# Row-half input layer, the first spectral filter moved into ScalarE's gelu, most high-part roundings on VectorE, bias banks shared out, passes written out

### What is the reference?

```python
# x: (16, 32, 96, 96) float32; _gn is a group norm over 16 groups of two channels
x = x + _L0_conv_ref(_gn(x), ...)      # 9x9 convolution, 32 -> 32 channels, Gaussian taps, + bias
x = x + _L1_conv_ref(_gn(x), ...)
# _L1_conv_ref(x, ...):
x  = conv1x1(x, w_in) + b_in                       # 32 -> 64 channels, the input layer
xp = 8x8 patches of x
f  = rfft2(xp) * fft1                              # first spectral filter
y  = gelu(concat(f.real, f.imag))                  # exact gelu
xp = irfft2(complex(y) * fft2)                     # second spectral filter
x  = depthwise 7x7 (x, w_dw) + b_dw, then gelu
x  = conv1x1(x, w_out) + b_out                     # 64 -> 32 channels
```

### Which lines change?

The input layer's stationary and moving operands are cut to 64 rows: each position pair becomes two matmuls, one on rows 0 to 63 and one on rows 64 to 127, each with half as many moving columns (128 for 256), into four banks per trip, three trips in a pass at steps 10, 13 and 16. VectorE adds the bias in eight of the twelve banks; for four, ScalarE copies and GpSimd adds the bias. `scale_spectrum` on VectorE is gone: ScalarE's gelu reads PSUM, with fft1 as its per-partition scale, one instruction for each of a group's four channels. VectorE rounds the eight inner blocks of an image to high parts and ScalarE the four outer ones. The weights of the convolution in the steps change, steps are taken in pairs from 24 and not from 20, the preparation of chunks follows the tables NORMAL, LEAN and MIX, and all passes of all engines are written out.

```diff
+WIN_TRIPS = (10, 13, 16)
+WIN_POS = PAIRS // 2
-CONV_WEIGHT = [20 if n == 0 else 3 if n < DFT_STEP else 16 if n < IDFT_STEP else 14 if n < DW_STEP
+CONV_WEIGHT = [20 if n == 0 else 5 if n < 10 else 6 if n < DFT_STEP else 16 if n < IDFT_STEP else 14 if n < DW_STEP
                else 10 if n < DFT_STEP + GROUPS else 12 for n in range(STEPS)]
 def taken(n, conv):
-    if not conv or n < IDFT_STEP:
+    if not conv or n < DW_STEP:
         return (n,)
     return () if n % 2 else (n, n + 1)
+def settled(n):
+    return n if n < DW_STEP else n | 1
+NORMAL = {a: settled(FINISH[a]) for a in range(ACCS) if (a + AHEAD) % PARTS == 0}
+LEAN = {a: settled(FINISH[a] + 1) for a in NORMAL}
+MIX = {a: settled(LEAN[a] + 1) for a in NORMAL}
...
-        win = sb("win", [P, C2, BANDS])
+        win = sb("win", [P, C2, 2])
-        two_ps = [ps("two_ps0"), ps("two_ps1")]
+        two = ctx.enter_context(nc.psum_tensor("two_ps", [P, 1024], F32))
+        two_ps = [two[:, 0:512], two[:, 512:1024]]
+        LENT = [(r, bank) for r in range(len(WIN_TRIPS) - 1) for bank in (1, 3)]
...
 # GpSimd
+                    for r in (win_trips(n) if spectral else ()):
+                        for k, (t, bank) in enumerate(LENT):
+                            if t == r:
+                                pool.wait_ge(win_copied, len(LENT) * last + k + 1)
+                                to, _ = win_bank(r, bank)
+                                pool.tensor_tensor(to, to, win_bias(), ALU.add).then_inc(win_biased, 1)
-            with pool.Fori(1, B - 1) as it:
+            for it in range(1, B - 1):
                 one_pass(it, True, True, True)
 # ScalarE
             def gelu_spectrum(last, m):
-                    act.wait_ge(scaled, 2 * GROUPS * last + 2 * (m + 1))
-                    nc.scalar.activation(spectrum[0:NFR, m % YRING], spectrum[0:NFR, m % YRING], ACT.Gelu).then_inc(gelu1, 1)
+                    act.wait_ge(dft_done, GROUPS * last + m + 1)
+                    if m >= YRING:
+                        act.wait_ge(idft_done, GROUPS * last + m - YRING + 1)
+                    for c in range(GC):
+                        nc.scalar.activation(spectrum[0:NFR, m % YRING, c].rearrange("f (n p) -> f p n", p=2),
+                                             two[0:NFR].rearrange("f (p n) -> f p n", p=2)[:, :, NPOS * c:NPOS * (c + 1)],
+                                             ACT.Gelu, scale=fft1_col[0:NFR, GC * m + c:GC * m + c + 1]).then_inc(gelu1, 1)
...
+                    for r in (win_trips(n) if spectral else ()):
+                        for bank in (b for t, b in LENT if t == r):
+                            act.wait_ge(win_done, NWIN * last + 4 * r + bank + 1)
+                            to, product = win_bank(r, bank)
+                            nc.scalar.activation(to, product, ACT.Copy).then_inc(win_copied, 1)
...
                     for i, a in ahead(it, n, conv, prep):
-                        split_high(i, a, isinstance(i, int) and i == 0 and a < PARTS)
+                        if a % PARTS < POOL_PARTS:
+                            split_high(i, a, i == 0 and a < PARTS)
 # VectorE
+            def transforms(it, n, conv, prep):
+                for i, a in ahead(it, n, conv, prep):
+                    if a % PARTS >= POOL_PARTS:
+                        transform(i, a)
+                        wait_xt(dve, i, a)
+                        if i or a >= PARTS:
+                            dve.wait_ge(conv_done, ACCS * i + a + 1 - PARTS)
+                        v.tensor_copy(x_hi[:, a % PARTS, :, PAD9:PAD9 + W], xt[:, a % 2, :, :]).then_inc(hi_inner, 1)
-            def scale_spectrum(last, m):
...
+                    for r in (win_trips(n) if spectral else ()):
+                        for bank in range(4):
+                            if (r, bank) not in LENT:
+                                dve.wait_ge(win_done, NWIN * last + 4 * r + bank + 1)
+                                to, product = win_bank(r, bank)
+                                v.tensor_tensor(to, product, win_bias(), ALU.add).then_inc(win_ready, 1)
...
 # TensorE, forward
-                        pe.wait_ge(scaled, 2 * GROUPS * last + 2 * m)
+                        pe.wait_ge(gelu1, GC * (GROUPS * last + m))
 # TensorE, the input layer
-                        for t in (2 * w, 2 * w + 1):
-                            j = t % PAIRS
-                            done = mm(win_ps[w % 4][:, BANDS * C2 * (t % 2):BANDS * C2 * (t % 2 + 1)],
-                                      xbn[:, r, 2 * j:2 * j + 2, :].rearrange("p a n -> p (a n)"),
-                                      win[:, :, :].rearrange("p o q -> p (o q)"), start=True, stop=True)
+                        for third in range(2):
+                            for t in range(WIN_POS):
+                                j = WIN_POS * third + t
+                                for h in range(2):
+                                    rows = slice(PX * h, PX * (h + 1))
+                                    done = mm(win_ps[2 * third + h][:, P * t:P * (t + 1)],
+                                              xbn[rows, r, 2 * j:2 * j + 2, :].rearrange("p a n -> p (a n)"),
+                                              win[rows].rearrange("p o q -> p (o q)"), start=True, stop=True)
...
```

More of the change, by code:

```diff
@@ L72 @@
 STEPS = 40
-WIN_STEP, DFT_STEP, IDFT_STEP, DW_STEP = 9, 18, 20, 24
+WIN_TRIPS = (10, 13, 16)
+WIN_POS = PAIRS // 2
+DFT_STEP, IDFT_STEP, DW_STEP = 18, 20, 24
 XBN_STEP = 6
@@ L90, in taken @@
 def taken(n, conv):
-    if not conv or n < IDFT_STEP:
+    if not conv or n < DW_STEP:
         return (n,)
     return () if n % 2 else (n, n + 1)
+def settled(n):
+    return n if n < DW_STEP else n | 1
 FINISH = {a: n for n in range(STEPS) for a in finished(n)}
+NORMAL = {a: settled(FINISH[a]) for a in range(ACCS) if (a + AHEAD) % PARTS == 0}
+LEAN = {a: settled(FINISH[a] + 1) for a in NORMAL}
+MIX = {a: settled(LEAN[a] + 1) for a in NORMAL}
 SPLIT = []
 for _a in range(ACCS):
-    SPLIT.append(min(STEPS - 1, max([FINISH[_a] + (1 if (_a + AHEAD) % PARTS else 3), *SPLIT[-1:]])))
+    SPLIT.append(min(STEPS - 1, max([settled(FINISH[_a] + (3 if _a in NORMAL else 1)), *SPLIT[-1:]])))
 assert PARTS * (CHUNKS - 1) - AHEAD in [a for n in range(STATS_STEP + 8) for a in finished(n)]
@@ L193, in build @@
         leaned, mixed, xt_pool, xt_dve = sem("leaned"), sem("mixed"), sem("xt_pool"), sem("xt_dve")
-        hi_ready, lo_ready = sem("hi_ready"), sem("lo_ready")
+        hi_outer, hi_inner, lo_ready = sem("hi_outer"), sem("hi_inner"), sem("lo_ready")
         conv_done, x1_ready = sem("conv_done"), sem("x1_ready")
@@ L197, in build @@
         xbn_ready = sem("xbn_ready")
-        win_done, win_ready = sem("win_done"), sem("win_ready")
+        win_done, win_ready, win_copied, win_biased = sem("win_done"), sem("win_ready"), sem("win_copied"), sem("win_biased")
         dft_done, idft_done = sem("dft_done"), sem("idft_done")
         z_even, z_odd = sem("z_even"), sem("z_odd")
-        scaled, gelu1, weighted = sem("scaled"), sem("gelu1"), sem("weighted")
+        gelu1, weighted = sem("gelu1"), sem("weighted")
         side_ready = [sem(f"side_ready{i}") for i in range(ZPAIRS)]
@@ L206, in build @@
         stored = sem("stored")
-        NWIN = BR * PAIRS // 2
+        NWIN = 4 * len(WIN_TRIPS)
+        LENT = [(r, bank) for r in range(len(WIN_TRIPS) - 1) for bank in (1, 3)]
+        DVE_BANKS = [4 * r - sum(t < r for t, _ in LENT) for r in range(len(WIN_TRIPS) + 1)]
         X1_ADDS = CHUNKS * ADDS[-1]
@@ L224, in wait_xt, with win_bank, win_bias, high @@
                 engine.wait_ge(xt_dve, DVE_PARTS * (CHUNKS * i + s) + j - POOL_PARTS + 1)
-        def win_units(n):
-            return range(n - WIN_STEP, n - WIN_STEP + 1) if 0 <= n - WIN_STEP < NWIN else range(0)
+        def win_bank(r, bank):
+            third, h = divmod(bank, 2)
+            at = PAIRS * r + WIN_POS * third
+            return (patches[:, :, :].rearrange("p o (q t) -> p o q t", q=BANDS)[:, :, 2 * h:2 * h + 2, at:at + WIN_POS],
+                    win_ps[bank][:, 0:P * WIN_POS].rearrange("p (t o q) -> p o q t", t=WIN_POS, o=C2))
+        def win_bias():
+            return bin_row[:, :].unsqueeze(2).unsqueeze(3).broadcast_to([P, C2, 2, WIN_POS])
+        def high(a):
+            return hi_outer if a % PARTS < POOL_PARTS else hi_inner
+        def win_trips(n):
+            return [r for r, step in enumerate(WIN_TRIPS) if step == n]
         def halo_parts(m, c):
@@ L250, in ahead, with new_chunks @@
             return [t for a in range(ACCS) if conv and SPLIT[a] == n for t in target(it, a, prep)]
-        def new_chunks(it, n, conv, prep):
-            return [(i, t // PARTS) for a in range(ACCS) if conv and FINISH[a] == n for i, t in target(it, a, prep) if t % PARTS == 0]
+        def new_chunks(steps, it, n, conv, prep):
+            return [(i, t // PARTS) for a in steps if conv and steps[a] == n for i, t in target(it, a, prep)]
```

(84 more changed lines are left out.)

### What did one profiled run look like?

The page is one execution under the profiler, slowest core; times in us unless marked ns, Lnnn a source line. Parts: engine busy times, 40 slices in busy tenths (PEclk is TensorE's granted clock), DMA queues, the critical chain, the costliest instruction groups (busy, mean ns, idle before and its releaser), DMA issues.

```text
span 1793.9 us, 39590 instructions
## 1 busy us (share of the span) xinstructions
PE 1674.5 (93%) x14208; PEld 1448.4 (81%) x14208; DVE 1185.2 (66%) x2826; ACT 850.8 (47%) x1963; POOL 622.8 (35%) x683
## 2 busy tenths in 40 slices
PE   0789999999999999999999999999999999999996
PEld 0778888889788888978888888888978888888855
DVE  7758486684857658485775848668485765848472
ACT  3216435363544626445362653536354462645564
POOL 4234243242433424243341424324243342424121
PEclk9899999999999999999999999999999999999989
DMA  7222322334232333422333232233423233322222
GB/s 133 36 44 68 73 67 61 68 87 80 61 71 60 77 67 79 84 59 60 65 79 78 68 73 65 63 69 86 80 62 72 61 74 67 79 55 64 57 72 68
DMA packets 219802, 125.28 MB, mean 70 GB/s; under 512 B 118744, under 2 KB 217432, under 8 KB 217432
## 3 DMA queue, kind: packets, MB, share of 16 engines
q1 hardware_dynamic: 219608, 122.76, 31.5%
HBM read 23.59 MB, written 18.87 MB: 24 GB/s over the span
## 4 chain that ended last, share of the span: by engine, by line
PE 31%; issue 29%; POOL 19%; DVE 11%; ACT 4%; SPq 2%; DMA 2%; POOLq 1%; DVEq 0%; ACTq 0%
PE conv_ps L890 12%; POOL yg L431 11%; PE inv_ps L913 6%; PE dw_ps L961 4%; POOL x_lo L424 3%; PE two_ps L903 3%; DVE patches L768 3%; DVE st L583 2%; SPq L360 2%; ACT z L494 2%; PE two_ps L988 2%; POOL xt L415 2%; DMA zside<-z 2%; PE two_ps L930 1%; PE inv_ps L988 1%
## 5 line engine op out<-in xcount | busy, mean ns | idle before, releaser
L890 PE MATMUL conv_ps<-x_hi,taps_lo 128*128 128x288 f32 x1728 | 566.2, 328 | 0.0
L890 PE MATMUL conv_ps<-x_hi,taps_hi 128*128 128x288 f32 x1728 | 529.7, 307 | 21.9 <-DVE taps_lo L833 14.9
L890 PE MATMUL conv_ps<-x_lo,taps_hi 128*128 128x288 f32 x1728 | 530.0, 307 | 0.0
L431 POOL TENSOR_TENSOR yg<-yg,fft_col 80x576 f32<-80x576 f32 x256 | 293.0, 1145 | 487.1 <-ACT yg L508 487.1
L750 DVE COPY z<-inv_ps 64x288 f32<-64x288 f32 (+2 forms) x768 | 332.3, 433 | 58.1 <-PE inv_ps L943 38.2
L890 PEld LDWEIGHTS conv_ps<-x_hi,taps_hi 128*128 128x128 f32 x1728 | 328.5, 190 | 43.9 <-issue 22.9
L890 PEld LDWEIGHTS conv_ps<-x_lo,taps_hi 128*128 128x128 f32 x1728 | 328.5, 190 | 32.2 <-issue 31.4
L890 PEld LDWEIGHTS conv_ps<-x_hi,taps_lo 128*128 128x128 f32 x1728 | 328.3, 190 | 24.8 <-issue 19.1
L508 ACT ACTIVATE yg<-yg 80x576 f32<-80x576 f32 x256 | 175.2, 684 | 298.5 <-DVE yg L738 298.4
L494 ACT ACTIVATE z<-inv_ps 64x288 f32<-64x288 f32 (+2 forms) x768 | 302.6, 394 | 23.9 <-PE inv_ps L943 5.0
L424 POOL TENSOR_TENSOR x_lo<-xt,x_hi 128x288 fp32r<-128x288 f32 x192 | 154.1, 803 | 372.1 <-ACT x_hi L478 372.1
(11 more groups left out here) (109 smaller groups left out, 1736.8 us busy)
## 6 DMA issues: line engine op xcount, KB each, us to landing
zside<-z SPq DMA_DIRECT2D x768, 78.0 KB, 2.8
x<-in_x_dram SPq DMA_DIRECT2D x64, 288.0 KB, 5.9
xb<-x SPq DMA_DIRECT2D x256, 72.0 KB, 2.1
out_dram<-xb SPq DMA_DIRECT2D x64, 288.0 KB, 4.0
dw<-in_dw_taps_dram SPq DMA_DIRECT2D x4, 1024.0 KB, 15.0
wout<-in_w_out_dram SPq DMA_DIRECT2D x8, 4.0 KB, 2.0
zside<-in_c_grid_dram SPq DMA_DIRECT2D x1, 121.5 KB, 2.1
xb<-in_l_weight_dram SPq DMA_DIRECT2D x4, 12.0 KB, 1.7
```

The costliest lines, as they stand in the source:

```text
L431: pool.tensor_tensor(spectrum[0:NFR, m % YRING], spectrum[0:NFR, m % YRING], fft2_col[0:NFR, GC * m:GC * (m + 1)].unsqueeze(2).broadcast_t ...
L890: done = mm(conv_ps[a % CONV_BANKS][:, 0:CN], taps[:, j, dx, :], data[:, j, :, dx:dx + W], start=(i == 0), stop=(i == MACS - 1))
```

### How fast was the old version?

| | |
|---|---|
| median of three runs | 1796.45 us (1791.68 to 1802.48) |
| the profiled execution, its own time | 1796.12 us |
| its span in the trace | 1793.9 us |
| granted TensorE clock, mean | 0.989 |
| TensorE (PE) busy | 1674.5 us, 93% |
| VectorE (DVE) busy | 1185.2 us, 66% |
| ScalarE (ACT) busy | 850.8 us, 47% |
| GpSimd (POOL) busy | 622.8 us, 35% |
| TensorE waits for VectorE's `patches`, all passes | 22.0 us |
| TensorE waits for the side columns' DMA, all passes | 9.3 us |

### What did the forecast say?

It took TensorE, busy 93% of the span, as the bound, with VectorE and ScalarE mattering only where TensorE waits for them. Sum: 1796 - 56 + 8 + 9 = 1757 us, range 1725 to 1800 us.

### Faster or slower?

The edit cost 2.4% of the run time.

The changed kernel takes 1840.29 us (median, 1838.57 to 1840.9) for 1795.8 us before: ratio 1.0237, 95% interval 1.0209 to 1.0265. It is slower by 2.4%. The profiled execution has a span of 1839.1 us.

What follows compares the result with a forecast made beforehand.

Steps and rivals of the forecast that it cites:

- the input layer's half: Input layer on TensorE, 16 passes: two row halves seem to stream at once, 3.5 us less a pass, 56 us in all.
- 8 us of waits in the passes with a convolution: Passes with a convolution: most added ScalarE work is hidden, but the gelu queues behind the pixels' gelu, 8 us of waits.
- 9 us more in the last spectral pass: Last spectral pass, no convolution: ScalarE already busy 25.3 of 28 us; 16 groups at 0.6 us more add some 9 us.
- The other side: 128-column loads stop halves overlapping, ScalarE's chain delays each inverse pair 0.2 us: gain vanishes, about 1825 us; slower 0.12.

### Why was the prediction wrong?

The prediction said 1757 us from three terms: 56 us less for the input layer's half, 8 us of waits in the passes with a convolution, and 9 us more in the last spectral pass. The kernel took 1840.29 us. The main cause is the filter's move into ScalarE's gelu. With that part alone put back on VectorE, the kernel took 1761.1 us; so it costs 79 us, and the rest of the change is worth 35 us of gain. In this part, the end stretch is the time from the last pass's input layer, the one spectral pass without a convolution, to the end of the kernel. A single step is one whose work TensorE and ScalarE take by itself, and not together with the next step's as a pair.

**The input layer: the overlap right, its size too large.** The prediction read from four-record groups of 64 rows that two halves stream at once. That is so: with the same matmuls over all 128 rows, in the same banks and order, the changed kernel took 44.3 us more (1884.62 us) and a middle pass 2.9 us more. But the prediction put 3.5 us a pass on it, 56 us. TensorE spends 5.3 us a pass on the input layer after the change and 7.8 us before, so the gain against the kernel before is about 2.6 us a pass, 41 us. The group that the prediction read says the same: 0.65 us for 0.97 us is a third less, and a third of 7.7 us is 2.5 us. In halves twelve records start within 0.75 us, 63 ns each; a record of 256 columns took 216 ns before, half of which, shared by two halves, is 54 ns, and each trip has a start and an end besides. The Trainium skill, in TensorE: Matmul & The Clock Gate, under Packing small matmuls, says that a weight load overlaps a running matmul when it goes to other rows of the array. The 63 ns agree with that, as one load takes 188 ns; but over full rows, too, a record with such a load started every 120 ns, so it is the matmuls' overlap that these runs tell apart.

**The end stretch: the failed step.** The prediction took ScalarE's busy time, 25.3 of 28 us in one window, for the limit, and added 0.6 us of new work for each of 16 groups, 9 us. That reads a busy share as if work were the limit. Four gelus came to 1.19 us, not 1.35 us, and ScalarE's work in the stretch rose by 10 us (8 us of gelus, 2 us of bank copies), close to the forecast; but the stretch rose from 87 to 125 us. What it missed is which engine frees the forward's PSUM banks, and where that instruction stands in its engine's order. Before, VectorE freed them, with the scaling first in its step. After the change ScalarE's gelu frees them, and it stands behind the copies to `z`, which wait for the step's inverse, and behind the pixels' gelu, which waits for the step's depthwise matmuls. So TensorE and ScalarE took turns: forward, inverse, copies, gelus, next forward, 4.9 to 6.2 us a group. With the gelu first in that pass alone, with the same instructions, the kernel took 1804.99 us and the stretch 87 us. With the filter on VectorE the stretch is 84 us. So the amount of work, the one thing that the prediction counted, is worth 3 us there, and the order 38 us.

**The lowered clock is part of it.** In that stretch the changed kernel's mean granted clock is 0.68, and 0.86 before; between the levels of 2.4 and 1.2 GHz this is (1 - 0.68) x 2 x 125 = 80 us at 1.2 GHz for some 24 us before. The first fall isn't the order's doing: in both kernels the clock falls behind the first forward transforms of this stretch, ahead of which TensorE waits 0.8 to 0.9 us before the change and 1.3 us after it. What the order adds is that the clock stays down and falls again: its mean is 0.51 from 1726 to 1750 us, where TensorE waits 2.5 us a group, then 1.00 for 3 us, 0.51 from 1753 to 1767 us, where it waits 1.8 us a group, and so on. With the gelu first the mean is 0.88, and the same 592 matmuls took 63.1 us of busy time and not 79.1 us, so against that kernel 16 of the 38 us are slower streaming and 22 us are idle time. This part of the lowered clock is an effect of the turns that the two engines take, since the reordering alone took it away. The Trainium skill, in TensorE: Matmul & The Clock Gate, under HAM oscillation, describes a kernel whose waits between bursts of matmuls cool the array, so that each burst runs at the half rate. This trace agrees (0.51 beside waits of 1.8 to 2.5 us a group), with a semaphore of ScalarE in the place of the DMA.

**The passes with a convolution: a queue on ScalarE foreseen, but not the one there was, and mis-sized.** The prediction said that the gelu queues behind the pixels' gelu and gave this 8 us. Against the kernel with the filter on VectorE a middle pass is 2.7 us longer, 39 us up to the last input layer. The filter's move by itself doesn't do that: in the kernel before, with nothing else changed, a middle pass took 106.3 us against 106.5 us (1835.66 us in all, the loss lying at the end). In the changed kernel the forwards of groups 3, 4, 5 and 6 started 1.0, 1.0, 1.0 and 0.6 us after the last convolution matmul, where they start after 0.23 us with the filter on VectorE. The steps 20 to 23 are single ones there. In a single step the gelu comes last, behind copies that wait for the inverse; no pixels' gelu is due yet. With the gelu first in the single steps of all passes these gaps went back to 0.23 us, a middle pass to 105.8 us, and the kernel took 1785.03 us, 0.6% under before. So ScalarE's order is shown as the cause of this part, 20 us. That the kernel with the filter's move alone escapes it fits the second part of the change, which pairs steps from 24 on and no longer from 20 on: in a pair the gelu of the first step comes ahead of the copies. This is read from the code and the gaps; the pairing wasn't put back by itself.

Of the 24 us that are left between 1785.03 and 1761.1 us, 16 us lie ahead of the last input layer. There the forward of group 15 still starts 1.4 us after the record ahead of it, for 0.21 us with the filter on VectorE: its banks' gelu stands behind a rounding to high parts that waits 3.5 us for GpSimd's `xt`. No run moved that rounding.

**The other side, as the prediction told it,** was 1825 us by weight loads that hold the halves back and a delay of 0.2 us a pair of inverse transforms. The time came out near it for another reason: the halves do overlap, and the waits were for the forward's banks.

**The sum with the measured terms:** 1796 - 41 (input layer) + 41 (the end) + 39 (waits ahead of it) gives 1835 us, 5 us under the measured time. The rest of the change (bank copies, roundings, weights and pairs, written-out passes) costs more than these 5 us, as TensorE's waits for `patches`, which no term of the prediction had, fell from 22.0 to 6.7 us at the same time. Which of these parts costs what wasn't taken apart.

### What carries over to other kernels?

When an operation moves to another engine, ask first who frees the buffer that the bound engine waits for, and what stands ahead of that instruction in the new engine's order; its duration comes second. An instruction that releases a buffer of the bound engine belongs ahead of those that wait for the bound engine's later results in the same step; here that order was worth 55 of the 79 us that the filter's move cost (1840.29 to 1785.03 us). Read the stages without filler work on their own: with the filter's move alone in the kernel before, the same order cost nothing in a middle pass (106.3 us for 106.5 us), under the convolution's matmuls, and 38 us in the one pass without them.

### What did the runs show of the hardware?

In the kernel with both inverse transforms of a pair ahead of both depthwise groups, a wait of 2.0 us on TensorE in a middle pass came with a stretch at the lower clock (mean 0.57 over 8 us), and most middle passes had one; in the changed kernel waits of 0.7 us, three or four times in a middle pass, came with none. Four gelus of 80x144 from PSUM with a per-partition scale took 1.19 us end to end, against 0.68 us for one of 80x576 from SBUF: splitting in four and reading PSUM together cost 0.5 us, though the mean of one reads 384 ns. Twelve float32 records of 128 columns on two row halves in turn started within 0.75 us, and within 1.44 us over all 128 rows.
